# Two numbers for the "send" stage in the model that orders a fused transformer kernel

## The edit

The modelled duration of `send` goes from 1.2 to 1.0 us, and the 0.65 us by which the scheduler put off the time at which a `send` can start is left out.

```diff
-    ..., "scatter": ("gpsimd", 4.9), "send": ("gpsimd", 1.2),
+    ..., "scatter": ("gpsimd", 4.9), "send": ("gpsimd", 1.0),
...
                 before, ready, free = last_of.get(job, (None, 0.0, 0.0))
-                t = max(t, free if before == engine else ready) + (0.65 if stage == "send" else 0.0)
+                t = max(t, free if before == engine else ready)
                 asked[engine].append((rank, t, job, stage, index, bank, STAGES[stage][1] if us is None else us))
```

More of the change, by code:

```diff
@@ L206 @@
     "gate_exp": ("scalar", 0.25), "silu_z": ("scalar", 0.48), "weigh": ("scalar", 0.265), "plus_p": ("gpsimd", 0.46), "mix": ("vector", 1.4), "wsum": ("tensor", 0.86), "silu_t": ("scalar", 0.49), "lambda_exp": ("scalar", 0.25),
-    "index": ("gpsimd", 0.2), "ln_rstd": ("gpsimd", 1.36), "turned": ("gpsimd", 7.4), "silu_p": ("gpsimd", 2.64), "b_lo": ("gpsimd", 2.27), "scatter": ("gpsimd", 4.9), "send": ("gpsimd", 1.2),
+    "index": ("gpsimd", 0.2), "ln_rstd": ("gpsimd", 1.36), "turned": ("gpsimd", 7.4), "silu_p": ("gpsimd", 2.64), "b_lo": ("gpsimd", 2.27), "scatter": ("gpsimd", 4.9), "send": ("gpsimd", 1.0),
     "xload": ("sync", 0.6), "setup": ("sync", 0.6), "put": ("sync", 1.8), "direct": ("sync", 3.6), "stack": ("sync", 1.2), "mput": ("sync", 0.6), "weights": ("sync", 1.1),
```

## What the kernel has to compute

```python
def ffn(x, Wg, bg, W1, b1, W2, b2):
    gate_scores = softmax(x @ Wg + bg)
    top1_idx = jnp.argmax(gate_scores, axis=-1)
    top1_mask = jax.nn.one_hot(top1_idx, 8)
    top1_weight = jnp.sum(gate_scores * top1_mask, axis=-1, keepdims=True)
    h = silu(jnp.einsum('btd,edh->bteh', x, W1) + b1)
    o = jnp.einsum('bteh,ehd->bted', h, W2) + b2
    return jnp.sum(o * top1_mask[..., None], axis=2) * top1_weight

x = x + attn_a(layernorm(x), ...)    # 16 heads of 8 + 32 rotary-like columns
x = x + ffn(layernorm(x), ...)
x = x + attn_b(layernorm(x), ...)    # two softmaxes per head, out = (p1 - lam * p2) @ v
x = x + ffn(layernorm(x), ...)
```

## Where the time went without the edit

| what | value |
|---|---|
| median of three runs | 1538.54 us (1531.58 to 1544.93) |
| profiled execution, its own time | 1531.58 us |
| span in its profile | 1529.7 us |
| TensorE busy | 1388.8 us, 91% |
| VectorE busy | 1184.9 us, 77% |
| ScalarE busy | 1067.4 us, 70% |
| GpSimd busy | 678.9 us, 44% |
| mean granted TensorE clock | 0.965 of full speed |

### Its profile

The page is one execution under the profiler, slowest core; times in us unless marked ns, Lnnn a source line. Parts: engine busy times, 40 slices in busy tenths (PEclk is TensorE's granted clock), DMA queues, the critical chain, the costliest instruction groups (busy, mean ns, idle before and its releaser), DMA issues.

```text
span 1529.7 us, 26961 instructions
## 1 busy us (share of the span) xinstructions
PE 1388.8 (91%) x9162; PEld 598.8 (39%) x9162; DVE 1184.9 (77%) x2046; ACT 1067.4 (70%) x1939; POOL 678.9 (44%) x744
## 2 busy tenths in 40 slices
PE   7989899999999998899988999889889989999986
PEld 3323334335554332345443322323223234553375
DVE  6757788887777677777768799898998987777564
ACT  3556566676566666687778788788887877876832
POOL 5332343434423663288855542433524143864143
PEclk8999999999999996899999999999999999998999
DMA  2487576865762243446511343211201125642072
GB/s 81 126 262 253 180 222 196 258 189 175 228 197 68 77 157 94 155 151 183 145 42 36 114 146 111 63 49 43 63 22 57 49 83 178 194 133 92 18 246 85
DMA packets 125229, 199.80 MB, mean 131 GB/s; under 512 B 16728, under 2 KB 91186, under 8 KB 125094
## 3 DMA queue, kind: packets, MB, share of 16 engines
q1 hardware_dynamic: 115910, 184.23, 40.5%
q0 software_dynamic: 6016, 12.71, 2.4%
q10 hardware_dynamic: 3168, 1.15, 0.3%
HBM read 123.90 MB, written 72.59 MB: 128 GB/s over the span
## 4 chain that ended last, share of the span: by engine, by line
PE 64%; ACT 13%; DVE 10%; issue 5%; POOL 3%; DMA 2%; SPq 1%; ACTq 1%; another core or an unknown queue 0%; POOLq 0%; DVEq 0%
PE ps L1271 19%; PE ps L1238 11%; PE ps L1259 11%; ACT P L1461 9%; DVE Mb L1587 8%; PE ps L1367 5%; PE ps L1352 5%; PE ps L1204 4%; PE ps L1279 2%; PE ps L1220 1%; PE ps L1305 1%; ACT OR L1468 1%; PE ps L1324 1%; PE ps L1288 1%; PE ps L1244 1%
## 5 line engine op out<-in xcount | busy, mean ns | idle before, releaser
L1587 DVE TENSOR_REDUCE Mb<-ps 128x2 f32<-128x1024 f32 (+1 forms) x1006 | 922.9, 966 | 185.0 <-PE ps L1238 176.3
L1461 ACT ACTIVATE P<-ps 128x512 f32<-128x512 f32 (+1 forms) x1254 | 796.0, 702 | 203.6 <-PE ps L1259 172.9
L1259 PE MATMUL ps<-STK 32*128 32x512 f16 (+1 forms) x1536 | 396.1, 388 | 43.5 <-ACT P L1461 26.4
L1271 PE MATMUL ps<-P,V 128*32 128x512 f32 x3072 | 412.0, 619 | 0.9 <-ACT P L1461 0.2
L1238 PE MATMUL ps<-STK 32*128 32x512 f16 (+1 forms) x1536 | 375.2, 388 | 35.4 <-DVE Mb L1587 11.9
L1238 PEld LDWEIGHTS ps<-STK 32*128 32x128 f16 (+1 forms) x1536 | 101.5, 93 | 315.3 <-DVE Mb L1587 108.2
L1259 PEld LDWEIGHTS ps<-STK 32*128 32x128 f16 (+1 forms) x1536 | 107.2, 93 | 235.6 <-ACT P L1461 96.8
L1271 PEld LDWEIGHTS ps<-P,V 128*32 128x32 f32 x3072 | 65.2, 109 | 125.1 <-issue 111.5
L1861 POOL DMA_INDIRECT xs<-ROW,slot x64 | 63.9, 998 | 100.0 <-DVE slot L1678 84.5
L1825 POOL CAST HL<-RT 128x512 f16<-128x512 f32 x47 | 28.7, 611 | 170.3 <-ACT RT L1407 149.8
L1352 PE MATMUL ps<-XT,WE 128*128 128x128 f32 x696 | 96.2, 284 | 4.7 <-ACT XT L1491 2.6
(11 more groups left out here) (160 smaller groups left out, 1372.8 us busy)
## 6 DMA issues: line engine op xcount, KB each, us to landing
WE<-wx SPq DMA_DIRECT2D x87, 576.0 KB
STK<-qka SPq DMA_DIRECT2D x56, 480.0 KB
qka<-HL SPq DMA_DIRECT2D x84, 256.0 KB, 4.2
STK<-qkb SPq DMA_DIRECT2D x64, 256.0 KB
qkb<-HL SPq DMA_DIRECT2D x96, 128.0 KB, 2.4
X<-xs SPq DMA_DIRECT2D x77, 129.5 KB
xs<-pad SPq DMA_DIRECT2D x8, 1036.0 KB
qka<-HL SPq DMA_DIRECT2D x42, 128.0 KB
```

Source lines behind the costliest of these rows:

```text
L1259: mm = eng.matmul(ps[:, bank + i, :], l_, r_, start=True, stop=True)
L1271: mm = eng.matmul(ps[32 * j:32 * j + 32, OB, :], V[:, b % 3, kt, at:at + 32], P[:, st % 3, j, :], start=(kt == 0 and (b >= B or hh % 2 == ...
L1461: eng.activation(P[:, st % 3, j:j + n, :], ps[:, bank:bank + n, :], ACT.Exp, scale=SCALE_A if g < 4 * B else SCALE_B).then_inc(sem("exp"), 1)
L1587: eng.tensor_reduce(Mb[:, g % 2, at:at + 4 * n - 3:4], ps[:, bank:bank + n, :], AX, ALU.max).then_inc(sem("mx"), 1)
```

## Measured

The kernel now needs 1.2% more time.

| | before | changed |
|---|---|---|
| median of 8 runs | 1537.45 us (1528.20 to 1544.93) | 1555.55 us (1546.62 to 1561.79) |
| ratio, with its 95% interval | | 1.0119 (1.0082 to 1.0157) |
| span of the profiled execution | 1529.7 us | 1555.1 us |
| mean granted TensorE clock in it | 0.965 | 0.955 |

A forecast was written before the change was run, and what follows sets the result against it. The prediction took the kernel as bound by TensorE, busy for 91% of the span; 2 us of GpSimd waiting and 2 to 3 us of loads gave 1543 us, between 1527 and 1561, with 1% each way allowed for a reshuffle.

The forecast's parts named there:

- the sum behind 1543 us: Whole kernel: 2 us from GpSimd's extra waiting and 2 to 3 us from loads on SyncE, with a reshuffle allowance on top.
- the allowance of 1% for a reshuffle: TensorE's order over some 1,170 us may be reshuffled, of either sign, which no row can size; 1% allowed each way.
- the model had been about right and would now believe sends ready too early: Scheduler's model of the 92 sends: each now believed ready 0.65 us and over 0.85 us earlier than it is.
- sends that wait for VectorE's combining instruction: On GpSimd, sends met sooner in its order stand waiting for VectorE ahead of ready work; at most 92 x 0.65 us.
- At most 60 us of extra waiting on GpSimd: 92 sends x 0.65 us on an engine idle for 56% of the span; at 3% of the chain, 2 us.
- The strongest way to a slower end: First two segments: 46 sends each stand 0.65 us before normalisation or splitting TensorE waits for; 30 us, about 1568 us.
- nothing changes in the tail, and nothing before 360 us: No change before the first send at 360.9 us; no tail gain, as GpSimd has only sends in the last 45 us.
- The loads ordered after a send: On SyncE, loads of rows and of x2 are placed earlier and may wait; 2 to 3 us.

## Looking back

### Why the time came out at 1555 us and not at 1543 us

The kernel became slower mainly because the scheduler, no longer putting sends off by 0.65 us, placed all 46 sends of the blocks that GpSimd finishes itself right behind the addition that feeds them, 13 before. Each such send stands 0.8 us, a block takes 4.86 instead of 4.24 us on GpSimd, and TensorE waits for the activations that GpSimd makes in between (12.8 instead of 1.9 us). Executions of one kernel differ mostly by the TensorE clock granted, so spans are also compared at equal clock (each moved by 11.5 us for 0.01 of mean clock). Swapping each of these sends with the stage behind it, every other engine's list untouched, brought the ratio from 1.0119 to 1.0068, the span at equal clock from 1547.3 to 1537.6 us (1533.7 us before the change) and TensorE's idle time from 151.1 to 144.1 us (140.9 us before); putting them right behind the addition in the kernel before, and nothing else, made the ratio 1.0108, 1548.4 us at equal clock and 154.0 us of idle time. The rest is not settled: it lies with the redrawn lists of all engines and with the granted clock. A new set of lists alone moved the kernel by -0.6% when the modelled duration went from 1.20 to 1.21 us, and with the delay alone left out, the same 46 sends so placed, it took 0.9959 of the time before; swapping the sends apart there made it slower, by 5.9 us at equal clock. So the place of the sends is the largest cost found in these lists, and not one that every set of lists has to pay.

The 1555 us lie in the range of 1527 to 1561 us, but the sum behind 1543 us did not lead there: it had 4 to 5 us by another path, and it was the allowance of 1% for a reshuffle that made the range wide enough. That is luck. Slower by over 1% had been given 0.31, within 1% 0.55.

Point by point:

- That the model had been about right and would now believe sends ready too early: held. The wait of a send for its producer measured 0.79 us; the model had 0.78 and keeps 0.13 us.
- That this reaches the time through sends that wait for VectorE's combining instruction: wrong. Those waits grew from 97.6 to 107.3 us in all, and the changed kernel with the GpSimd sends swapped apart had 107.6 us of them and was faster. With the delay kept only for sends behind VectorE the kernel took 1.0134 of the time before; with it kept only for sends behind GpSimd's own addition, 0.9971. The prediction read all 92 sends as released by VectorE. The half of the sends that matters is the one whose producer is GpSimd; there the scheduler counts the engine free at once after the addition, with nothing in between for the 0.8 us, and the 0.65 us had been all that made room for another stage.
- At most 60 us of extra waiting on GpSimd, of which 2 us count, as GpSimd holds 3% of the chain: the pricing is the step of the sum that failed. The extra waiting ahead of sends was 31 us (120.3 to 151.5 us), within the bound. But the share was an average over the whole span. Where GpSimd makes the activations and sends, it was busy for 53.7 of 70 us (1300 to 1370 us, before), and 0.6 us more per block fell on TensorE; GpSimd's share of the whole chain rose to 10%. What the place of the sends is worth in these lists is 9.7 us at equal clock and 7.0 us of TensorE's idle time (the swap), and not 2 us. The new share is no measure of it either: with the delay alone left out it was 8%, and the kernel no slower.
- The strongest way to a slower end, 30 us through the 46 sends of the first two segments: the waiting ahead of these grew by 21 us (74.4 to 95.7 us), and at group 80, behind them all, the changed kernel was 8 us later (1242 instead of 1234 us). Most of the loss came behind that.
- That nothing changes in the tail, and nothing before 360 us: held. Both kernels pass group 32 at the same time (585 us), and the stretch behind group 95 took 81 instead of 83 us.
- The loads ordered after a send would wait for 2 to 3 us more: SyncE's waits for landed sends before a row load did grow, from 58.1 to 81.4 us in total (36.1 + 21.0 + 1.0; 47.4 + 31.3 + 2.7), and those before a load of x2 from 17.6 to 21.4 us. What of that reached the end was not separated.
- The reshuffle of either sign, up to 1% each way: borne out in kind and about in size, by the 0.6% that 0.01 us in the model brought. The main estimate gave it no sign; here the kernel was slowed by the waits and by what is left of the loss at once.

The granted clock went the same way as the loss. Of the 25 us between the two profiled executions, 15 us are TensorE busier with the same matmuls, at a mean clock of 0.955 instead of 0.965 of the full 2.4 GHz, which by its two levels is about 140 instead of 107 us at 1.2 GHz. In the attention groups 80 to 95, where 19 of the 25 us were lost, 10 us were added while GpSimd was busy for only 19 of 71 us and the clock was 0.76 instead of 0.92; this part is not GpSimd's pace, at least not directly. Five executions of the changed kernel at 0.955 or 0.956 had spans of 1554.9 to 1559.9 us, and two at 0.963 had 1544.7 and 1547.5 us. Whether TensorE's idle time behind GpSimd brings the clock down, or both follow from the new lists, no run here separates. GpSimd's new list in a kernel whose other lists are the old ones, and the duration of 1.0 us with the delay kept for all sends, were not tried.

### What to carry to other kernels

A delay in a scheduler's model that looks like a fudge can be what keeps a consumer from standing right behind its producer on one engine; before it goes, look at what the order does with the pair, on each engine that can be the producer, and measure: parting the pairs gave 9.7 us back in one set of lists and cost 5.9 us in another. Weigh an engine's lost time by its share in the stretch where the loss falls, not by its share of the whole chain. And where every list is drawn up anew, time a change without meaning (here 1.20 to 1.21 us, -0.6%) before giving a difference of 1% to a cause; comparing executions at equal clock made each kernel's time sharp to 1 to 2 us.

### What the runs showed of the hardware that was not expected

- A send, an indirect DMA issued by GpSimd, starts 0.79 to 0.81 us after the recorded end of its producer, be that on VectorE or on GpSimd itself, but 0.15 us after a tensor instruction, and 0.30 us after another such DMA, when what it waits for is long done. Between two tensor instructions of GpSimd, the second waiting for the first, there are 0.07 us. The Trainium skill, "Perfetto Trace Analysis", section DMA Instruction — SWDGE (GPSIMD), says that such an instruction has no start marker of its own. The rows here do give a start, about 1.0 us ahead of the end; what of the 0.8 us is waiting and what is unrecorded work can't be had from them.
- Executions of one kernel on one chip differed by 1.5% (1521.7 to 1544.1 us in one sitting), almost wholly by the granted clock: 0.01 of mean clock goes with about 11 us, with 1.4 us of scatter around that line.
- An engine's list that no longer fits the others' costs far more than the waits inside it: 1.0300 with only GpSimd's list exchanged.
